# A completed block's rows ahead of the low part of the unit two further on, on VectorE in the second pass

## The chip, the core and the metric

The kernel runs on one core of a Trainium2 chip. The metric is the device time of one execution in microseconds, as the median of three runs. Five engines work side by side, each through its own list of instructions in order: TensorE (PE in the profile; its weight loads are PEld), VectorE (DVE), ScalarE (ACT), GpSimd (POOL), and SyncE (SP), which here issues DMAs. They wait for each other by semaphores.

## What is computed

The inputs are `x` (4096 x 128) and a matrix `adj` (4096 x 4096) with few entries that are not zero. Cut to what matters, the reference is

```python
h = relu(layernorm(x))
S = (h @ W_l) @ (h @ W_r).T
x = x + adj @ h + gamma * (softmax(S) @ h @ W_h @ W_g)
h = relu(layernorm(x))
xw = h @ weight
scale = sum(d_list * filt * d_list, axis=0)
x = x + adj @ (scale[:, None] * (adj @ xw)) + bias
```

The second half multiplies by `adj` twice: Y = adj @ xw, then Z = scale * Y, then adj @ Z. All of it is in 32-bit floats. A product is made of three faster ones: each operand is split into a high part (a copy of it in the type fp32r) and a low part (the operand less that copy), and high x high, high x low and low x high are summed.

## The kernel before

The 4096 rows are worked on in 8 blocks of 512. The first pass computes attention and `adj @ h` for all blocks and keeps `adj`, turned, in DRAM (`adjT`). The second pass, which the change touches, reads `adjT` again. It is a list of 28 visits, each to a block c and one half of the columns (0 or 1), with a kind: `y` (adds to Y), `z` (adds to the result) or `yz` (both from one reading). A visit has 8 units, so there are 224. A unit is a 128 x 1024 piece of `adjT`:

- SyncE loads four units with one DMA of 2 MB (`load2`, L288) into one of five buffers (`adj_raw` and `slots` in the trace). A buffer is free once the low part of the last of its former four units is done.
- ScalarE copies a unit into its high part (`high2`, L801), VectorE subtracts that from the unit for the low part (`low2`, L606). High and low go into a ring of four pairs of buffers, in this order: `qsplit`, `asplit`, `asplit`, `probT`. A pair is free once the unit four before is done on TensorE.
- TensorE multiplies: six matmuls for a unit of kind y (L1048 to L1050) or z (L1053 to L1055), twelve for yz (`unit2`).

At the end of 16 visits a block's sum is complete; there are eight ends for Y (kind y below, the list's numbers k = 0 to 7) and then eight for the result (kind z, k = 8 to 15). The ends k = 8 to 11 lie 16 units apart, those from k = 12 on come 8 units after the one before. With u for the number of units done by then, this happens:

- ScalarE takes the sum out of PSUM into `uT` (`take2`, L811). TensorE turns it with four transposes (`rows2`, L989), between unit u and unit u+1. The result is the block's 512 rows, as four tiles of 128 x 128 in one PSUM bank.
- Kind y: ScalarE writes the scaled rows' high part into `stat_hi` (`rows_high`, L821, four instructions), VectorE their low part into `stat_lo` (`rows_done`, L618, four instructions).
- Kind z: VectorE adds the block's old rows, which a DMA has brought into `xb`, and writes `hn` or `oT` (`rows_done`, L625, one instruction). ScalarE then stores the sum with four DMAs (`store`, L831).

There is no scheduler: the order on each engine is written out by these loops. In the second pass each engine goes through y, the number of a unit, and does what is due at y. On VectorE that is the low part of unit y+2, and the rows of the end at u = y−2; so the rows meet the low part of unit u+4. On ScalarE it is, in this order, the high part of unit y+2, `take2` of the end at u = y, `rows_high` of the end at u = y−1, `store` of the end at u = y−3. So ScalarE writes the high part of the rows ahead of the high part of unit u+4, and issues the store behind the high part of unit u+5 and ahead of that of u+6. Units count from 0 here: unit u is the first one behind the end.

Of the kernel before, what the change touches and what calls it, by code (L numbers as in the profile page):

```python
# [5 lines left out]
def preln_attention_graph_kernel(nc, x, adj, w_l, w_r, w_h, w_g, gamma, d_list, weight, filt, bias, out):  # L6
# [47 lines left out]
    done_at = {y: (m, kind, c) for m, (y, kind, c) in enumerate(DONE)}  # L54
# [4 lines left out]
    with ctx:  # L59
# [96 lines left out]
        def wait(eng, s, value):  # L156

            if value > 0:
                eng.wait_ge(s, value)


        def block_tiles(t3, c):

            h, cp = c // 4, c % 4
            return t3[:, HT * h:HT * (h + 1), :].rearrange("p (j k) d -> p k j d", k=4)[:, cp]
# [22 lines left out]
        def first_units(n):  # L188
            return [u for u in range(ONE) if first_cycle[u] == n]
# [8 lines left out]
        def second_units(n):  # L198


            if n < ONE:
                return [n - ONE]
            if n < ONE + TAIL_CYCLES:
                return [2 * (n - ONE), 2 * (n - ONE) + 1]
            return [n - ONE + TAIL_CYCLES]
# [198 lines left out]
        def _(dve):  # L404
# [31 lines left out]
            def x_norm(t0):  # L436

                for t in range(t0, t0 + 4):
                    nc.vector.tensor_scalar(xs[:, t, :], xs[:, t, :], xmom[:, 2, t:t + 1], xmom[:, 1, t:t + 1],
                                            ALU.subtract, ALU.mult).then_inc(norm_ok, 1)  # L440
                dve.wait_ge(norm_ok, 4 if t0 < HT else 8)
                nc.vector.tensor_scalar(xs[:, t0:t0 + 4, :], xs[:, t0:t0 + 4, :], 0.0, None, ALU.max).then_inc(relu_ok, 1)

            def key_low(g):
                dve.wait_ge(key_hi_ok, g + 1)
                cols = slice(512 * g, 512 * g + 512)
                ps = one[(2, 3, 6)[g % 3]]
                nc.vector.tensor_tensor(keyT_lo[:, cols], ps, keyT_hi[:, cols].bitcast(f32), ALU.subtract)\
                  .then_inc(keyT_done, 1)
# [34 lines left out]
            def score_move(n):  # L484
                b, v = n // GB, n % GB
                j, i = v // 2, v % 2
                dve.wait_ge(sco_raw, n + 1)
                if b > 0:

                    wait(dve, p_turned, GB * (b - 1) if j < 2 else GB * (b - 1) + 4)  # L490
                if b == 1 and v == 0:

                    dve.wait_ge(hT_raw, 8)
                    dve.wait_ge(stat_lo_ok, 4)
                nc.vector.tensor_scalar(slot[slot_of[b][j][i]], scores_of(n)[:, :], -1.0, None, ALU.mult, ALU.min,  # L495
                                        accum_out=pmin[:, v:v + 1]).then_inc(sco_out, 1)
                if i == 1:
                    dve.wait_ge(sco_out, n + 1)
                    g, c = b % 2, b // 2
                    if g == 0 and j == 0:  # L500
                        wait(dve, exp_ok, 16 * (c - 1))
                    nc.vector.tensor_reduce(nmax[:, c % 2, g, j:j + 1], pmin[:, 2 * j:2 * j + 2], AX.X, ALU.min)\  # L502
                      .then_inc(max_ok, 1)

            def turn(n):
                m = n // LU
                if n % LU == 0:
                    dve.wait_ge(adj_loaded[m % 2], 16 * NQ * (m // 2 + 1))
                if n >= NT:
                    dve.wait_ge(hi_ok, n - NT + 1)  # L510
                    dve.wait_ge(lo_pool, n - NT + 1)
                    dve.wait_ge(kept[n % NT], 16 * (n // NT))
                src = adj_in[m % 2].rearrange("p (a b s) -> p b a s", a=16, s=SQ)[:, 2 * (n % LU):2 * (n % LU) + 2]
                dst = turned[n % NT].rearrange("p (b a s) -> p b a s", b=2, s=SQ)
                nc.vector.transpose(dst, src).then_inc(adj_turned, 1)  # L515
# [30 lines left out]
            def rows_add(c):  # L546
                dve.wait_ge(rows_raw, c + 1)
                dve.wait_ge(att_ok, 2 * c + 1)
                r = xb_all[:, c % 2]
                nc.vector.tensor_tensor(r, misc[0].rearrange("p (j d) -> p j d", j=CT), r, ALU.add).then_inc(rows_ok, 1)  # L550
# [33 lines left out]
            def xw_low(c):  # L584
                dve.wait_ge(xw_hi_ok, c + 1)
                if c < BLOCKS - 1:
                    wait(dve, xw_kept, 32 * c)
                    hi, lo = xw_new[:, 0], xw_new[:, 1]
                else:
                    hi, lo = block_tiles(xw_hi, c), block_tiles(xw_lo, c)  # L590
                nc.vector.tensor_tensor(lo, misc[0].rearrange("p (j d) -> p j d", j=CT), hi.bitcast(f32), ALU.subtract)\
                  .then_inc(xw_lo_ok, 1)
# [15 lines left out]
            def rows_done(k):  # L608

                _, kind, c = DONE[k]  # L610
                dve.wait_ge(rows_raw, BLOCKS + k + 1)
                ps = misc[k % 2].rearrange("p (j d) -> p j d", j=CT)
                if kind == "y":
                    dve.wait_ge(z_hi_ok, k + 1)
                    hi, lo = block_tiles(stat_hi, c), block_tiles(stat_lo, c)
                    for j in range(CT):
                        t = HT * (c // 4) + c % 4 + 4 * j
                        last = nc.vector.scalar_tensor_tensor(lo[:, j], ps[:, j], scale[:, t:t + 1], hi[:, j].bitcast(f32),  # L618
                                                              ALU.mult, ALU.subtract)
                    last.then_inc(z_ok, 1)  # L620
                else:
                    i = k - 8
                    dve.wait_ge(xb_in[i % 2], 16 * NQ * 4 + 16 * (i // 2 + 1))
                    wait(dve, stored[i % 2], 16 * NQ * (i // 2))
                    nc.vector.tensor_tensor(outb[i % 2], ps, xb_all[:, i % 2], ALU.add).then_inc(out_ready, 1)  # L625

            for n in range(-TURN_AHEAD, CYCLES + 4):
                if 0 <= n < ONE:
                    score_move(n)
                turns = first_units(n + TURN_AHEAD)  # L630
                for u in turns[:1]:
                    turn(u)

                if n == 0:
                    x_norm(TILES - 4)
                if 3 <= n < 7:
                    key_low(n + 1)

                if n == 13:
                    dve.wait_ge(pe_setup, 3)  # L640
                    nc.vector.tensor_copy(wT[:, 2, :], misc[0][:, 0:D])
                    nc.vector.tensor_copy(scale[:, :], misc[0][:, D:D + TILES]).then_inc(products_ok, 1)
                if n == 15:
                    dve.wait_ge(pe_setup, 4)
                    nc.vector.tensor_copy(whg[:, :], misc[0][:, 2 * D:3 * D]).then_inc(products_ok, 1)
                if n < ONE + 17 and n >= 0:
                    c, at = n // 16 - 1, n % 16
                    if c >= 1 and at == 0:
                        xw_low(c - 1)
                    if 0 <= c < BLOCKS:  # L650
                        if at == 1:
                            coef_first(c)
                        if at == 2:
                            coef_second(c)
                        if at == 3:
                            att_add(c, 0)
                        if n in add_cycle:
                            rows_add(add_cycle[n])
                        if at == 10:
                            att_add(c, 1)  # L660
                        if at == 11:
                            norm_stats(c)
                        if at == 12:
                            norm_moments(c)
                        if at == 13:
                            norm_second(c)
                    if at == 7 and c + 2 < BLOCKS:
                        query_low(c + 2)
                if 0 <= n - TR_LAG < ONE:
                    prob_low(n - TR_LAG)  # L670
                for u in turns[1:]:
                    turn(u)
                for y in second_units(n):
                    if 0 <= y + 2 < TWO:
                        low2(y + 2)
                    if y - 2 in done_at:
                        rows_done(done_at[y - 2][0])

        @block.scalar
        def _(act):  # L680
# [467 lines left out]
```

## Time and profile before

| | us |
|---|---|
| median of 3 runs | 1092.99 |
| lowest and highest | 1092.27, 1093.29 |
| the profiled execution, as timed | 1092.39 |
| its span in the profile | 1090.6 |
| TensorE busy | 1056.0 (97%) |
| TensorE weight loads busy | 877.0 (80%) |
| VectorE busy | 840.8 (77%) |
| ScalarE busy | 720.4 (66%) |
| GpSimd busy | 331.4 (30%) |

The profile is of one execution. Its timed duration is 1.8 us over its span, the time around the first and the last instruction, and 0.6 us under the median. TensorE's granted clock averages 0.989 of full speed over the span and is 1.00 from 690 us to the end of the second pass's loads. Busy shares are means over stages with different limits; what an edit is worth is read from the stage that it is in. The second pass runs from some 738 us to the end.

### The profile page before, as it was taken

The numbers are of one execution on the slowest core, as the hardware profiler recorded it, in microseconds if no ns is written. First come the engines' busy times: TensorE is split into PE (matmuls) and PEld (weight loads), VectorE is DVE, ScalarE is ACT, GpSimd is POOL, SyncE is SP. The second block draws the span as 40 slices with busy tenths as digits, with TensorE's granted clock in tenths as the row PEclk, the third lists the DMA queues.
The fourth block names the chain that finished last, engine by engine and source line by source line (L and its number), as shares of the span: only waits on it lengthen the run. The fifth ranks groups of instructions, "written<-read, shape, count | busy, mean of one in ns | idle before, by whom it ended". The sixth has DMA issues, their size and how long they took to land.

```text
span 1090.6 us, 14834 instructions
## 1 busy us (share of the span) xinstructions
PE 1056.0 (97%) x5266; PEld 877.0 (80%) x5266; DVE 840.8 (77%) x1336; ACT 720.4 (66%) x1033; POOL 331.4 (30%) x151
## 2 busy tenths in 40 slices
PE   4799999999999999999999999999999999999998
PEld 3588888888888888888888888887878888887776
DVE  5868788788778878878788787778885666588886
ACT  4756667657666667666666756857884555577774
POOL 0454545545544545445445545101000000000000
PEclk7899999999999999999999999999999999999999
DMA  9368978968978879889789788787997776699991
GB/s 204 94 164 218 236 193 201 281 182 215 259 193 219 245 203 229 225 210 242 206 212 250 218 210 306 255 356 322 411 349 301 261 277 229 236 351 390 384 360 39
DMA packets 120729, 270.95 MB, mean 248 GB/s; under 512 B 8016, under 2 KB 94800, under 8 KB 113232
## 3 DMA queue, kind: packets, MB, share of 16 engines
q1 hardware_dynamic: 115760, 267.77, 80.0%
q10 hardware_dynamic: 4896, 2.23, 0.7%
q8 instruction: 42, 0.69, 0.3%
q14 instruction: 31, 0.25, 0.1%
HBM read 195.00 MB, written 74.97 MB: 248 GB/s over the span
## 4 chain that ended last, share of the span: by engine, by line
PE 82%; DVE 7%; ACT 5%; issue 3%; ACTq 1%; POOL 0%; DMA 0%; DVEq 0%
PE bank L941 15%; PE bank L953 10%; PE bank L966 5%; PE bank L968 5%; PE bank L981 5%; PE bank L983 5%; PE bank L967 5%; PE bank L982 5%; PE bank L1048 4%; PE bank L1050 4%; PE bank L1049 4%; PE bank L1053 4%; PE bank L1055 4%; PE bank L1054 3%; ACT asplit L801 1%
## 5 line engine op out<-in xcount | busy, mean ns | idle before, releaser
L366 POOL TENSOR_TENSOR asplit<-turned,asplit 128x1024 fp32r<-128x1024 f32 x128 | 306.5, 2395 | 321.3 <-ACT asplit L733 321.3
L742 ACT ACTIVATE probT<-bank 128x512 fp32r<-128x512 f32 x256 | 138.9, 595 | 191.7 <-PE bank L953 191.4
L495 DVE TENSOR_SCALAR_CACHE_REDUCE slots<-bank 128x1024 f32<-128x1024 f32 x128 | 156.4, 1222 | 107.0 <-PE bank L941 104.9
L941 PE MATMUL bank<-keys,qsplit 128*128 128x512 f32 x768 | 203.2, 401 | 6.3 <-DVE slots L495 4.9
L521 DVE TENSOR_TENSOR probT<-bank,probT 128x512 fp32r<-128x512 f32 x256 | 163.3, 678 | 25.4 <-ACT probT L742 24.0
L941 PEld LDWEIGHTS bank<-keys,qsplit 128*128 128x128 f32 x768 | 144.3, 192 | 37.6 <-DVE slots L495 3.0
L515 DVE STREAM_TRANSPOSE turned<-adj_raw 128x1024 f32<-128x1024 f32 x128 | 158.9, 1242 | 1.9 <-DMA adjT<-turned 1.6
L733 ACT ACTIVATE asplit<-turned 128x1024 fp32r<-128x1024 f32 x128 | 135.4, 1058 | 34.0 <-PE bank L983 33.3
L751 ACT ACTIVATE slots<-slots,small 128x1024 f32<-128x1024 f32 x128 | 147.7, 1154 | 4.0 <-DVE small L502 3.9
L953 PEld LDWEIGHTS bank<-ident,slots 128*128 128x128 f32 x1024 | 119.3, 140 | 18.1 <-ACT slots L751 1.4
L953 PE MATMUL bank<-ident,slots 128*128 128x128 f32 x1024 | 132.6, 272 | 1.0 <-ACT slots L751 1.0
L981 PE MATMUL bank<-asplit,stat_hi 128*128 128x512 f32 x256 | 111.0, 434 | 2.1 <-POOL asplit L366 2.1
L966 PE MATMUL bank<-probT,stat_hi 128*128 128x512 f32 x256 | 100.7, 393 | 1.0 <-DVE probT L521 1.0
L983 PE MATMUL bank<-asplit,stat_lo 128*128 128x512 f32 x256 | 101.1, 395 | 0.0
L982 PE MATMUL bank<-asplit,stat_hi 128*128 128x512 f32 x256 | 100.4, 392 | 0.0
L968 PE MATMUL bank<-probT,stat_lo 128*128 128x512 f32 x256 | 100.4, 392 | 0.0
L967 PE MATMUL bank<-probT,stat_hi 128*128 128x512 f32 x256 | 99.8, 390 | 0.0
L606 DVE TENSOR_TENSOR asplit<-slots,asplit 128x1024 fp32r<-128x1024 f32 x65 | 78.9, 1221 | 24.8 <-ACT asplit L801 24.2
L801 ACT ACTIVATE asplit<-slots 128x1024 fp32r<-128x1024 f32 x65 | 68.4, 1059 | 18.9 <-PE bank L1055 13.2
L606 DVE TENSOR_TENSOR asplit<-adj_raw,asplit 128x1024 fp32r<-128x1024 f32 x50 | 60.9, 1221 | 21.1 <-ACT asplit L801 20.2
L801 ACT ACTIVATE asplit<-adj_raw 128x1024 fp32r<-128x1024 f32 x50 | 52.7, 1058 | 15.3 <-PE bank L1055 12.8
L966 PEld LDWEIGHTS bank<-probT,stat_hi 128*128 128x128 f32 x256 | 48.2, 188 | 13.2 <-DVE probT L521 2.3
(156 smaller groups left out, 1783.2 us busy)
## 6 DMA issues: line engine op xcount, KB each, us to landing
adj_raw<-in_adj_dram SPq DMA_DIRECT2D x128, 512.0 KB, 8.6
adjT<-turned SPq DMA_DIRECT2D x128, 512.0 KB, 5.4
slots<-adjT SPq DMA_DIRECT2D x32, 2048.0 KB, 9.6
adj_raw<-adjT SPq DMA_DIRECT2D x24, 2048.0 KB, 9.6
xw_dram<-xw_new SPq DMA_DIRECT2D x14, 256.0 KB, 8.0
xb<-in_x_dram SPq DMA_DIRECT2D x32, 64.0 KB, 6.3
x_dram<-xb SPq DMA_DIRECT2D x8, 256.0 KB, 6.3
keys<-xw_dram SPq DMA_DIRECT2D x2, 1024.0 KB, 11.6
```

The costliest lines, as they stand in the source:

```text
L366: nc.gpsimd.tensor_tensor(a_lo[n % 2], turned[n % NT], a_hi[n % 2].bitcast(f32), ALU.subtract)\
L495: nc.vector.tensor_scalar(slot[slot_of[b][j][i]], scores_of(n)[:, :], -1.0, None, ALU.mult, ALU.min, accum_out=pmin[:, v:v + 1]).then_inc( ...
L515: nc.vector.transpose(dst, src).then_inc(adj_turned, 1)
L521: nc.vector.tensor_tensor(pT_lo[:, cols], pT_ps[:, cols], pT_hi[:, cols].bitcast(f32), ALU.subtract)\
L941: last = mm(sco_ps[:, 512 * f:512 * (f + 1)], a, k[:, col:col + 512], start=s, stop=e)
L953: last = tr(pT_ps[:, 512 * k + P * j:512 * k + P * (j + 1)], slot[slot_of[b][j][i]][:, col:col + P], ident[:, :])
L966: mm(pv_ps, stat_hi[:, t, :], hi, start=v == 0 and k == 0, stop=False)
L967: mm(pv_ps, stat_hi[:, t, :], lo, start=False, stop=False)
L968: last = mm(pv_ps, stat_lo[:, t, :], hi, start=False, stop=v == GB - 1 and k == 1)
L981: mm(acc_ps, stat_hi[:, t, :], hi, start=n % UNITS == 0 and k == 0, stop=False)
L982: mm(acc_ps, stat_hi[:, t, :], lo, start=False, stop=False)
L983: last = mm(acc_ps, stat_lo[:, t, :], hi, start=False, stop=n % UNITS == UNITS - 1 and k == 1)
```

## The change

In the second pass's loop of VectorE two statements change places: the call that finishes the rows of the end at u = y−2, and the low part of unit y+2.

```diff
                 for y in second_units(n):
+
+                    if y - 2 in done_at:
+                        rows_done(done_at[y - 2][0])
                     if 0 <= y + 2 < TWO:
                         low2(y + 2)
-                    if y - 2 in done_at:
-                        rows_done(done_at[y - 2][0])
```

Nothing else differs: the same instructions, the same buffers, the same semaphores. At the last end (u = 224) there is no low part behind the rows.

The first place is an end of kind y, on VectorE, at the second such end (k = 1). `asplit`, `probT` and `qsplit` are low parts of units; the row that writes `asplit<-slots` is that of unit u+4 before, and `stat_lo` are the rows. Before:

```order
L606 TENSOR_TENSOR qsplit<-adj_raw,qsplit 128x1024 [waits unit_done,hi_ok]
L606 TENSOR_TENSOR asplit<-adj_raw,asplit 128x1024 [waits unit_done,hi_ok]
L606 TENSOR_TENSOR asplit<-slots,asplit 128x1024 [waits unit_done,hi_ok]
L618 SCALAR_TENSOR_TENSOR stat_lo<-bank,scale,stat_hi 128x128 [waits z_hi_ok,rows_raw]
L618 SCALAR_TENSOR_TENSOR stat_lo<-bank,scale,stat_hi 128x128 x3
L606 TENSOR_TENSOR probT<-slots,probT 128x1024 [waits unit_done,hi_ok]
```

And changed:

```order
L606 TENSOR_TENSOR qsplit<-adj_raw,qsplit 128x1024 [waits unit_done,hi_ok]
L606 TENSOR_TENSOR asplit<-adj_raw,asplit 128x1024 [waits unit_done,hi_ok]
L618 SCALAR_TENSOR_TENSOR stat_lo<-bank,scale,stat_hi 128x128 [waits z_hi_ok,rows_raw]
L618 SCALAR_TENSOR_TENSOR stat_lo<-bank,scale,stat_hi 128x128 x3
L606 TENSOR_TENSOR asplit<-slots,asplit 128x1024 [waits unit_done,hi_ok]
L606 TENSOR_TENSOR probT<-slots,probT 128x1024 [waits unit_done,hi_ok]
```

The four instructions of the rows now stand ahead of the low part of unit u+4 (`asplit<-slots`), and the low part of u+5 (`probT`) comes one instruction further behind them.

The second place is an end of kind z, on VectorE, at k = 11. `oT<-bank,xb` is the addition, which the store waits for; `asplit<-adj_raw` ahead of it is the low part of unit u+4, `asplit<-slots` that of u+3. Before:

```order
L606 TENSOR_TENSOR asplit<-slots,asplit 128x1024 [waits unit_done,hi_ok]
L606 TENSOR_TENSOR asplit<-adj_raw,asplit 128x1024 [waits unit_done,hi_ok]
L625 TENSOR_TENSOR oT<-bank,xb 128x512 [waits stored1,xb_in1,rows_raw]
L606 TENSOR_TENSOR probT<-adj_raw,probT 128x1024 [waits unit_done,hi_ok]
L606 TENSOR_TENSOR qsplit<-adj_raw,qsplit 128x1024 [waits unit_done,hi_ok]
```

And changed:

```order
L606 TENSOR_TENSOR asplit<-slots,asplit 128x1024 [waits unit_done,hi_ok]
L625 TENSOR_TENSOR oT<-bank,xb 128x512 [waits stored1,xb_in1,rows_raw]
L606 TENSOR_TENSOR asplit<-adj_raw,asplit 128x1024 [waits unit_done,hi_ok]
L606 TENSOR_TENSOR probT<-adj_raw,probT 128x1024 [waits unit_done,hi_ok]
L606 TENSOR_TENSOR qsplit<-adj_raw,qsplit 128x1024 [waits unit_done,hi_ok]
```

The addition has moved ahead of the low part of unit u+4, and with it the wait for the load of `xb` and for an earlier store out of the same buffer (`stored1`).

## Rows read from the trace of the kernel before

**Rows 1.** Waits of TensorE's weight loads, 690 us to the end: total, times, longest.

```profile
PEld bank L1053 <- DVE qsplit L606: 6.4, 7, 1.4
PEld bank L1048 <- DVE probT L606: 3.8, 7, 0.6
...
PEld bank L1053 <- DVE probT L606: 0.6, 1, 0.6
```

**Rows 2.** Timeline around the y end k = 0: start, length, engine, line, instruction.

```profile
776.85 1.14 ACT L821 ACTIVATE stat_hi<-bank,scale 128x128 fp32r<-128x128 f32 x4 [0.26 <-PE bank L989]
...
778.97 1.23 DVE L606 TENSOR_TENSOR asplit<-slots,asplit 128x1024 fp32r<-128x1024 f32 x1 [1.12 <-ACT asplit L801]
...
779.20 0.19 PEld L1048 LDWEIGHTS bank<-asplit,keys 128*128 128x128 f32 x1
...
780.11 1.12 DVE L618 SCALAR_TENSOR_TENSOR stat_lo<-bank,scale,stat_hi 128x128 fp32r<-128x128 f32 x4
...
780.56 0.19 PEld L1048 LDWEIGHTS bank<-asplit,keys 128*128 128x128 f32 x1
...
781.14 1.22 DVE L606 TENSOR_TENSOR probT<-slots,probT 128x1024 fp32r<-128x1024 f32 x1
...
782.41 0.19 PEld L1048 LDWEIGHTS bank<-probT,keys 128*128 128x128 f32 x1 [0.54 <-DVE probT L606]
```

**Rows 3.** Timeline around the z end k = 11.

```profile
1038.03 0.60 PE L989 MATMUL bank<-ident,uT 128*128 128x128 f32 x4
...
1038.45 1.23 DVE L606 TENSOR_TENSOR asplit<-slots,asplit 128x1024 fp32r<-128x1024 f32 x1 [0.62 <-ACT asplit L801]
...
1039.59 1.22 DVE L606 TENSOR_TENSOR asplit<-adj_raw,asplit 128x1024 fp32r<-128x1024 f32 x1
...
1040.06 1.07 ACT L801 ACTIVATE probT<-adj_raw 128x1024 fp32r<-128x1024 f32 x1 [0.70 <-PE bank L1055]
...
1040.72 0.68 DVE L625 TENSOR_TENSOR oT<-bank,xb 128x512 f32<-128x512 f32 x1
...
1041.44 2.18 ACTq L831 DMA_DIRECT2D out_dram<-oT  x4
...
1043.67 1.06 ACT L801 ACTIVATE qsplit<-adj_raw 128x1024 fp32r<-128x1024 f32 x1 [2.54 <-PE bank L1055]
...
1044.76 1.23 DVE L606 TENSOR_TENSOR qsplit<-adj_raw,qsplit 128x1024 fp32r<-128x1024 f32 x1 [2.22 <-ACT qsplit L801]
...
1045.07 0.39 PE L1055 MATMUL bank<-probT,stat_lo 128*128 128x512 f32 x1
...
1046.04 0.19 PEld L1053 LDWEIGHTS bank<-qsplit,stat_hi 128*128 128x128 f32 x1 [1.00 <-DVE qsplit L606]
...
1047.55 0.39 PE L1053 MATMUL bank<-asplit,stat_hi 128*128 128x512 f32 x1
```

**Rows 4.** Chain of waits around the z end k = 10: start, length, what.

```profile
1016.52 0.02 DVEq L604
...
1017.26 0.69 DVE hn L625
```

**Rows 5.** Windows: length, busy time of each engine, clock, DMA share, GB/s.

```profile
970.00:1060.00 90.00, 86.98 (x386) 70.34 (x385) 74.48 (x67) 64.80 (x66) 0.00 (x0) 1.00 0.99 382
```

**Rows 6.** The line of the unit loads, L288: issue to landing.

```profile
DMA to landing us min/median/max: 7.7/9.6/12.9
```

**Rows 7.** Timeline: two late loads, and the first readers of what they bring.

```profile
1047.21 0.32 SPq L288 DMA_DIRECT2D adj_raw<-adjT  x1
1047.57 0.43 SPq L302 DMA_DIRECT2D xb<-x_dram  x1
...
1065.11 0.68 DVE L625 TENSOR_TENSOR oT<-bank,xb 128x512 f32<-128x512 f32 x1
...
1069.62 1.04 ACT L801 ACTIVATE asplit<-adj_raw 128x1024 fp32r<-128x1024 f32 x1
```

**Rows 8.** The line of the loads of `xb`, L302: issue to landing.

```profile
DMA to landing us min/median/max: 3.1/9.1/9.6
```

## The prediction

> **What bounds the kernel now.** I read the page first (TensorE busy for 1056.0 of 1090.6 us), then the waits of the second pass, from 690 us on, because only that pass holds the moved code. TensorE's weight loads wait there for VectorE at block ends: seven times for the low part in `qsplit`, 6.4 us in all, and seven times plus once for the low part in `probT`, 3.8 + 0.6 = 4.4 us [rows 1]. Those 15 waits are the sixteen block ends less the last, which has no low part behind it. TensorE is otherwise without a gap there, so each of these waits is on the path. Then I read the timeline around one end of each kind. A unit of six matmuls lasts 1.36 us (its first weight load at 779.20, the next unit's at 780.56 [rows 2]), 0.23 for each matmul; a low part takes VectorE 1.14 us from start to start (1038.45 to 1039.59 [rows 3]). VectorE is slower than TensorE only where a completed block's rows are put between its low parts, and ScalarE only where it stands still.
>
> Let u be the number of units done at a block end. The four transposes of the block's rows stand on TensorE between units u and u+1. The moved rows then stand on VectorE ahead of the low part of u+4 instead of behind it.
>
> **Ends of kind y (eight).** ScalarE writes the high part of the rows until 776.85 + 1.14 = 777.99 [rows 2], and only then takes the high part of unit u+4. VectorE stands idle 1.12 us, until the low part of u+4 can start at 778.97. The rows follow at 780.11 and take 1.03 us, so the low part of u+5 starts at 781.14 and ends at 782.36; the weight load of u+5 starts at 782.41 after 0.54 us of waiting [rows 2]. The rows are what makes it late, and they would fit into VectorE's idle time.
>
> Now: what the rows wait for is there at 777.99 (the transposes are older). Rows at 778.02, low part of u+4 at 778.02 + 1.03 = 779.05, which is 0.08 later than before; it ends at 780.27. Unit u+4 asks for it at 780.56 [rows 2]: 0.25 us of margin after 0.04 for the signal. Low part of u+5 at 779.05 + 1.14 = 780.19, ends 781.41, asked for at 780.56 + 1.36 = 781.92. The whole wait of 0.54 us goes. What is late next is low part u+6: 781.33 to 782.55, asked for at 783.28. Nothing.
>
> What a wait costs is a little less than its length, since the matmuls behind it catch up: at the z end the matmul before the wait starts at 1045.07; the seventh behind it would have started at 1045.07 + 0.23 + 1.36 = 1046.66 and does at 1047.55, 0.89 late behind a wait of 1.00 [rows 3]. Taking 0.11 off each of eight, the y ends give 4.4 − 0.9 = 3.5 us.
>
> **Ends of kind z (seven that have a wait).** Here the rows are one addition of 0.68 us, and what makes TensorE late goes over ScalarE: it stores the block with four DMAs, which wait for that addition (ended 1041.40, first DMA 1041.44); they take 2.18 us, the high part of u+6 starts at 1043.67 although its buffer has long been free, the low part at 1044.76, and the weight load at 1046.04 after 1.00 us [rows 3].
>
> Now: transposes over at 1038.03 + 0.60 = 1038.63, the low part of u+3 starts at 1038.45, so the addition starts behind it at 1039.59 instead of 1040.72: 1.13 us earlier, done at 1040.27. The low part of u+4 moves from 1039.59 to 1040.19 and ends at 1041.41; unit u+4 is asked for two units and more after the matmuls of 1040 (its place is 1045.07 + 0.23 − 2 × 1.36 = 1042.58), so that costs nothing. The low part of u+5 stands behind both in either order. If the store starts with the addition's end, at 1040.30, it is over at 1042.48, high part of u+6 at 1042.53, low part at 1043.62 to 1044.84, and unit u+6 finds it (1045.07). All of the wait goes. Late next is again the low part of u+7, asked for at 1046.4 and there by 1045.98. Nothing.
>
> **Does a store start while an activation runs?** The high part of u+5 starts on ScalarE at 1040.06 and runs 1.07 us [rows 3], so the store at 1040.30 would be issued beside it; in the trace of before no store was ever free to try. Bound from below: it has to wait for that activation's end, 1041.13, and comes 0.31 earlier than before; from above: the full 1.13. The nearest row is one of VectorE: its queue passed the wait of a later low part (L604) at 1016.52, while the rows ahead of it in the program started only at 1017.26 [rows 4]. A queue runs ahead of its engine there by more than an instruction. I take the upper end. The Trainium skill (Perfetto Trace Analysis, DVE / Act Engine Instruction, and DMA Instruction — HWDGE) says the same: a sequencer is ready for its next instruction once the compute instruction is in the wait queue, and a DMA's semaphore is waited for on the sequencer itself; the row of L604 agrees, and by the opposite rule the z ends would give 2.2 us.
>
> Seven waits of 6.4 us less 7 × 0.11 are 5.6. The longest is 1.4 [rows 1], 1.3 of delay against a shift of some 1.2, so I leave 0.1 of it: 5.5 us. At the lower bound 7 × 0.31 = 2.2 us.
>
> **What else is moved.** No DMA queue of SP changes its order; each load's trigger is the low part with number 3 modulo 4, never the displaced u+4 (u is a multiple of 8). The added wait is that the low part of u+4 now stands behind the wait for the block's old rows from memory (`xb`) too. The closest case is the load issued at 1047.57 for the addition of 1065.11; the slowest landing is 9.6 us, so it is there 7.9 us early [rows 7, 8]. The tail behind the last unit keeps its order.
>
> **Sum.** 3.5 + 5.5 = 9.0 us off the profiled execution's 1092.39 (span 1090.6 and 1.8 around it): 1083.4. The median shown is 1092.99, 0.6 higher, which gives 1084.0. I forecast 1084.0 us.
>
> **Rivals.**
> A. The store waits behind the activation: 3.5 + 2.2 = 5.7 us, 1087.3 on the median. For it: no row shows a store beside an activation. Against it: rows 4.
> B. The transfers become the bound of the z ends. For it: the DMA engines are 0.99 busy from 970 to 1060 at 382 GB/s [rows 5]. Five of the z waits lie there, some 4.5 us; without them the same bytes need 382 × 90 / 85.5 = 402 GB/s. Against it: the load issued at 1047.21 is first read at 1069.62, 22.4 us later, and the slowest landing is 12.9 [rows 6, 7], so 9.5 us can be lost before anyone waits, twice the gain there. If it came, the z ends would give nothing: 1089.5. The Trainium skill (DMA: Bandwidth & Descriptors, Specifications) sets the HBM limit of a core at about 358 GB/s and the fabric's at 435; the 382 of the trace is above the first, so the measurement decides, and by the second 402 still fits.
> C. Slower. At the y ends the margin of u+4 is 0.25 us. If the rows waited longer for their high part, or four small instructions at once after a wait took longer than 1.03, the low part of u+4 would come late and with it every later one of VectorE, which has only 1.36 − 1.14 = 0.22 us per unit to win back. It decides from a lateness of 0.25 + 0.43 = 0.7 us at each y end together with no gain at z. With 1.2 us, the length of one low part, the y ends cost 8 × (1.2 − 0.25 − 0.43) = 4.2 us: 1097.2. Against it: every start above is a measured one.
> D. The order does not matter, because another signal (the high parts) holds the same units: within 0.2% of before, 1092.5. For it: in both kinds ScalarE is the releaser that the idle notes of VectorE name. Against it: at the y end the low part of u+5 starts right behind the rows, with no idle time of VectorE noted ahead of it [rows 2].
>
> **How the numbers follow.** Forecast 68%, A 16%, B 6%, D 5%, C 3%, and 2% for a gain beyond 10 us. Around the forecast, the stores' own length (2.18 here, up to 0.35 more elsewhere to judge by the wait of 1.4) and the correction for catching up give 1082.6 to 1085.6. To leave out at most two in ten the range has to reach over A: 1082.4 to 1088.0. A change of under 0.2%, 2.2 us, can't be told from none. The forecast, A and B are faster by more, D is the same, C slower; with something for errors in all of them: faster 0.92, same 0.05, slower 0.03.
>
> **What would show it.** In the waits of the second pass, the 4.4 us on `probT` and the 6.4 us on `qsplit` gone or under 1 us; VectorE's idle time ahead of the low part of u+4 filled by the rows at the y ends; the first store some 0.25 us after the start of an activation, while it runs (A: at its end); the weight load of u+4 without a wait (C: with one); the loads' slowest landing under 20 us (B: near 22, and ScalarE waiting for a DMA). I am wrong if the waits move to another unit of the same block end with the same length.

## The result

The changed kernel takes 1082.06 us (median of 4 executions, 1080.37 to 1083.62). The kernel before, measured in the same job, takes 1092.74 (4 executions, 1092.27 to 1093.29). The ratio is 0.9902, with a 95% interval of 0.9887 to 0.9918: 10.7 us less, where 9.0 were forecast, and 0.3 us below the lower end of the stated range. In microseconds the interval is some 9 to 12, so the forecast gain lies at its edge. The profiled execution of the changed kernel took 1083.34 us, 9.05 less than the profiled one of before (1092.39), against 9.0 in the prediction's sum; 0.2 of it lies ahead of the second pass, as the next section shows. So there are two questions: whether the steps of the sum are what happened, and where the rest between 9 and 10.7 us is from.

The page of the changed kernel, its first lines (busy time and share of the span, instructions):

```profile
span 1081.5 us, 14834 instructions
...
PE 1051.6 (97%) x5266; PEld 878.0 (81%) x5266; DVE 842.8 (78%) x1336; ACT 721.4 (67%) x1033; POOL 331.4 (31%) x151
```

Each engine has the same instructions as before; the span is 9.1 us shorter. Line numbers behind the edit are one higher in the changed kernel (L802 is L801 of before, L832 is L831).

The waits of TensorE's weight loads from 680 us on (total, times, longest), which answer to [rows 1]:

```profile
PEld bank L1049 <- DVE asplit L606: 2.1, 3, 1.0
PEld bank L1049 <- DVE qsplit L606: 1.2, 2, 0.6
PEld bank L990 <- ACT uT L812: 1.1, 1, 1.1
```

The seven waits on `qsplit` at the z ends and the eight on `probT` at the y ends are gone, 10.8 us of them. The five that are left in the first two lines lie at 740 to 757 us, where the second pass starts and no block ends; they stood in the kernel before with the same lengths. The last is the wait for the last block's sum, in the tail, unchanged.

The first y end in the changed kernel (timeline; it answers to [rows 2]; this execution is 0.14 us ahead of that of before here):

```profile
776.49 1.22 DVE L606 TENSOR_TENSOR asplit<-slots,asplit 128x1024 fp32r<-128x1024 f32 x1 [0.62 <-ACT asplit L802]
777.96 1.13 DVE L618 SCALAR_TENSOR_TENSOR stat_lo<-bank,scale,stat_hi 128x128 fp32r<-128x128 f32 x4 [0.25 <-ACT stat_hi L822]
779.00 1.22 DVE L606 TENSOR_TENSOR asplit<-slots,asplit 128x1024 fp32r<-128x1024 f32 x1
780.13 1.22 DVE L606 TENSOR_TENSOR probT<-slots,probT 128x1024 fp32r<-128x1024 f32 x1
```

```profile
780.39 0.19 PEld L1049 LDWEIGHTS bank<-asplit,keys 128*128 128x128 f32 x1
...
781.75 0.19 PEld L1049 LDWEIGHTS bank<-probT,keys 128*128 128x128 f32 x1
```

The rows' high part is ready at 777.84 (776.70 + 1.14). The rows stand in VectorE's idle time, from 777.96 instead of 780.11. The low part of u+4 starts at 779.00 and ends at 780.22; its unit's first weights are loaded at 780.39, the slot they would have had anyway (1.36 behind the unit before). The low part of u+5 comes at 780.13 instead of 781.14, and the weights of u+5 are loaded at 781.75 without a wait.

The first z end in the changed kernel (timeline; it answers to [rows 3], which shows another z end with the same pattern):

```profile
965.30 1.22 DVE L606 TENSOR_TENSOR asplit<-slots,asplit 128x1024 fp32r<-128x1024 f32 x1 [0.62 <-ACT asplit L802]
...
966.45 0.68 DVE L625 TENSOR_TENSOR hn<-bank,xb 128x512 f32<-128x512 f32 x1
...
966.91 1.07 ACT L802 ACTIVATE probT<-adj_raw 128x1024 fp32r<-128x1024 f32 x1 [0.70 <-PE bank L1056]
...
967.05 1.22 DVE L606 TENSOR_TENSOR asplit<-adj_raw,asplit 128x1024 fp32r<-128x1024 f32 x1
967.16 1.94 ACTq L832 DMA_DIRECT2D out_dram<-hn  x4
...
969.15 1.06 ACT L802 ACTIVATE qsplit<-adj_raw 128x1024 fp32r<-128x1024 f32 x1 [1.17 <-PE bank L1056]
...
970.24 1.23 DVE L606 TENSOR_TENSOR qsplit<-adj_raw,qsplit 128x1024 fp32r<-128x1024 f32 x1 [0.84 <-ACT qsplit L802]
```

The addition follows the low part of u+3 directly and ends at 967.13. The store's first DMA is issued at 967.16, 0.25 us after ScalarE began the high part of u+5 and while it runs (to 967.98). The store ends at 969.10, the high part of u+6 starts at 969.15, 2.24 behind the start of that of u+5; before it was 3.61 (1040.06 to 1043.67 [rows 3]).

### The profile page after: what moved, and what is told of

Read it like the earlier page. It is cut to its first block, busy times and chain, and to the rows that moved or that the text cites. A ratio compares the mean times of both kernels' runs of the same rounds, so it can differ in the third digit from the quotient of the medians.

```text
span 1081.5 us, 14834 instructions
## 1 busy us (share of the span) xinstructions
PE 1051.6 (97%) x5266; PEld 878.0 (81%) x5266; DVE 842.8 (78%) x1336; ACT 721.4 (67%) x1033; POOL 331.4 (31%) x151
## 4 chain that ended last, share of the span: by engine, by line
PE 91%; DVE 4%; ACT 2%; issue 1%; POOL 0%; DMA 0%; ACTq 0%; DVEq 0%
PE bank L942 15%; PE bank L954 10%; PE bank L1054 5%; PE bank L1056 5%; PE bank L1055 5%; PE bank L967 5%; PE bank L969 5%; PE bank L982 5%; PE bank L984 5%; PE bank L968 5%; PE bank L983 5%; PE bank L1049 5%; PE bank L1051 5%; PE bank L1050 5%; PE bank L1000 1%; PE bank L990 1%
## 5 line engine op out<-in xcount | busy, mean ns | idle before, releaser
L802 ACT ACTIVATE asplit<-slots 128x1024 fp32r<-128x1024 f32 x65 | 68.4, 1059 | 18.9 <-PE bank L1056 13.2
L802 ACT ACTIVATE asplit<-adj_raw 128x1024 fp32r<-128x1024 f32 x50 | 52.7, 1059 | 15.4 <-PE bank L1056 12.8
```

## Second pass and start, apart

Both questions need the span cut in two. The second pass begins in every kernel with the same wait, of 0.60 us, for the first low part (in the trace of before at 740.19). What lies behind it is the second pass, what lies ahead of it is shared by all kernels of the first table, whose code there is the same.

| kernel | first wait at, us | from there to the end, us | waits at y ends | waits at z ends |
|---|---|---|---|---|
| before | 740.19 | 350.4 | 4.4 | 6.4 |
| before, again (none_again) | 737.13 | 351.3 | 4.4 | 7.1 |
| changed | 740.00 | 341.5 | 0 | 0 |
| changed, again (both_again) | 736.92 | 342.5 | 0 | 1.0 |
| rows early at y ends only (y_only) | 737.04 | 347.6 | 0 | 6.8 |
| rows early at z ends only (z_only) | 737.38 | 344.9 | 4.3 | 0 |

The right-hand columns are the edit. The column of the start differs by 3 us between executions of one and the same program.

## Experiments

### Each half alone, and both kernels again

One edit in the loop of VectorE, with `'y'` for y_only and `'out'` for z_only:

```diff
+                    early = y - 2 in done_at and done_at[y - 2][1] == 'y'
+                    if early:
+                        rows_done(done_at[y - 2][0])
                     if 0 <= y + 2 < TWO:
                         low2(y + 2)
-                    if y - 2 in done_at:
+                    if y - 2 in done_at and not early:
                         rows_done(done_at[y - 2][0])
```

> The rows stand ahead of the low part at the eight ends of kind y only, behind it at the ends of kind z. By the prediction's terms: 3.5 us less than before, the waits on probT gone, the seven waits on qsplit unchanged at 6.4 us. Rival: the two kinds are not independent (a later z end starts from another state of the ring), and it gives under 2 or over 5 us.

> The rows stand ahead of the low part at the ends of kind z only. By the prediction's terms: 5.5 us less than before, the waits on qsplit gone, the eight waits on probT of 0.54 us each unchanged. Rival: as for the other half, under 4 or over 7 us. If the excess of the gain comes from the ends of kind z (earlier stores), this kernel gains 7 and y_only 3.5.

> The changed kernel once more. Its four executions lay in two groups (1080.4 and 1080.8, 1083.3 and 1083.6 us), the profiled one in the upper, 9.05 us under the profiled one of before, as forecast. Theory S: the two groups come from the start of the kernel, where TensorE's granted clock rises, and have nothing to do with the edit: the kernel before has them too, and against it this one is 9.0 us faster within a group. Rival E: the edit itself gives about 12 us in some executions and 9 in others, and the kernel before stays within 1092.3 to 1093.3.

> The kernel before, under a name of its own, so that it gets as many executions as the changed one, with a granted clock for each. Theory S: some executions near 1089.5 us at a mean clock 0.002 higher. Rival E: all within 1092 to 1093.5.

Measured, against 18 executions of before (1091.61 us, 1090.08 to 1094.14): y_only 1088.99 (ratio 0.9968, 0.9954 to 0.9982), z_only 1084.80 (0.9939, 0.9925 to 0.9952), both 1082.04 (0.9911, 0.9897 to 0.9925), none 1090.83 (0.9991, 0.9981 to 1.0002).

The halves are independent: each removes its own waits and leaves the other kind's as they were. From the table: 341.5 us is the second pass without any wait at a block end; y ends in the old order add 344.9 − 341.5 = 3.4 (forecast 3.5), z ends in the old order add 347.6 − 341.5 = 6.1 (forecast 5.5). Their sum, 9.5, lies between the 8.9 and 9.8 us that both together add in before and none_again. The ratios agree with less precision: 3.5 us (2.0 to 5.0) and 6.7 us (5.2 to 8.2).

The kernel before also has both starts, so theory S holds in that the 3 us of the start are not the edit's doing. It does not hold in that there are two neat groups: the executions of before fill the range from 1089 to 1094, and in the trace of spread_before (below) the second pass starts between the two, at 738.63. Rival E falls.

### What the clock does at the start

Windows of 10 us of the start, in before (columns: window and length, busy time of each engine, granted clock as a share of 2.4 GHz, DMA share, GB/s):

```profile
30.00:40.00 10.00, 7.41 (x32) 5.83 (x31) 7.99 (x13) 6.68 (x13) 1.97 (x1) 0.83 0.42 63
40.00:50.00 10.00, 6.64 (x32) 4.91 (x31) 8.90 (x16) 9.40 (x16) 4.22 (x2) 1.00 0.23 91
50.00:60.00 10.00, 7.93 (x27) 6.21 (x26) 5.12 (x9) 3.77 (x6) 7.53 (x4) 0.66 0.17 69
```

and in none_again, the same program:

```profile
30.00:40.00 10.00, 7.89 (x41) 5.89 (x39) 7.99 (x13) 6.66 (x14) 1.75 (x1) 1.00 0.36 58
40.00:50.00 10.00, 6.83 (x24) 5.05 (x25) 8.70 (x16) 9.39 (x15) 4.44 (x2) 0.84 0.25 99
50.00:60.00 10.00, 8.27 (x43) 6.88 (x43) 7.33 (x11) 6.15 (x11) 7.38 (x4) 0.99 0.24 93
```

In before the clock is at its lower level from about 52 to 59 us, 0.66 on average from 50 to 60; in none_again it is 0.99 there. In none_again it falls too, but sooner, from about 47 to 50 us, where TensorE has little to do. From 44 to 52 us TensorE is busy for 3.5 of 8 us in before and for 4.1 in none_again. What it does behind that stretch goes at either level of its clock. The chain of waits of before there:

```profile
53.67 0.43 PE bank L982
54.10 0.43 PE bank L983
54.53 0.43 PE bank L981
...
55.81 2.56 PE bank L941 x6
58.37 0.43 PE bank L966
...
60.07 0.87 PE bank L953 x8
```

and of none_again:

```profile
53.63 0.24 PE bank L981
54.10 0.23 PE bank L983
54.33 1.36 PE bank L941 x6
57.06 0.87 PE bank L953 x8
```

A matmul of 512 columns takes 0.43 us at the lower level (1.2 GHz) and 0.23 at the upper (2.4 GHz); six score matmuls take 2.56 against 1.36. By the next group of turns (60.07 against 57.06) it is 3.0 us, and that stays to the end: 740.19 − 737.13 = 3.1. What makes one execution take the one course and the next the other is open. The test is whether without such a gap the late fall still comes.

```diff
+            def warm(ps, count):
+                for _ in range(count):
+                    tr(ps[:, 0:P], ident[:, :], ident[:, :])
...
                 if n == GB:
                     pe.wait_ge(keyT_done, 8)
+                    warm(misc[0], 16)
...
                 c, g, b = unit_of(n)
+                if n == 0:
+                    warm(misc[0], 10)
                 pe.wait_ge(lo_pool, n + 1)
```

warm_all has, besides, 3, 3 and 12 such transposes ahead of the first three groups of turns, 16 ahead of the first queries and 6 behind them. warm_before is warm_all with VectorE's order of before.

> The changed kernel, and TensorE does transposes of the identity into an unused bank while it waits at 44 to 52 us: 16 ahead of the scores of unit 8, 10 ahead of the first unit of adj. Theory: the start has two courses because TensorE stood idle there and the granted clock then either stays at the upper level or falls to the lower (1.2 GHz) until about 59 us, which costs 3 us by 60 us; kept busy it doesn't fall, the mean is that of the better course, 1081 us, in every execution, and the spread under 1 us instead of 3. Rival: the course is set earlier (20 to 35 us, where the records differ too), or by something outside the kernel: both groups stay, at 1081 and 1083.5.

> As warm_mid, and more such transposes in the waits from 10 to 24 us (3, 3 and 12 ahead of three groups of turns, 16 ahead of the first queries, 6 behind them). In all traces the clock is at the lower level from about 13 to 31 us, and the first queries and 18 score matmuls, some 6 us, run in it. Theory: kept busy, these run at the upper level, and 2 to 3 us more are gained over warm_mid, 1078.5 us. Rival: work there waits for VectorE and ScalarE anyway, or the clock does not stay up: no more than 0.5 us, or a loss where the transposes themselves delay a group of turns.

> The order of the kernel before on VectorE, with the transposes that keep TensorE busy at the start (as in warm_all). The start then has one course, so the difference to warm_all is the move alone, free of the start's spread. By the prediction's sum: 1077.4 + 9.0 = 1086.4 us, 9.7 at most where the stores are long. If the move gave 10.7, as the first comparison of medians had it, 1088.

Measured: warm_mid 1081.39 us (4 executions, 1081.15 to 1081.79; ratio 0.9901, 0.9886 to 0.9915), warm_all 1077.37 (4, 1077.16 to 1077.44; 0.9863, 0.9848 to 0.9878), against 1092.42 of before (7). The spread of 3 us has shrunk to 0.6 and 0.3, and warm_all's clock is at the upper level in every window of the start:

```profile
10.00:20.00 10.00, 6.23 (x51) 5.28 (x49) 7.87 (x36) 6.45 (x16) 0.00 (x0) 1.00 1.14 211
20.00:30.00 10.00, 6.83 (x32) 5.09 (x33) 7.49 (x24) 7.16 (x13) 3.62 (x2) 1.00 1.13 209
...
50.00:60.00 10.00, 10.00 (x54) 8.43 (x54) 7.05 (x12) 5.61 (x9) 6.62 (x4) 1.00 0.55 159
```

Its second pass begins at 733.22 us and takes 342.3 us; that of warm_mid begins at 737.36, within 0.5 us of the earliest start above (736.92). So a clock that stays up at 52 us is worth the 3 us of the start's spread, and the transposes at 10 to 24 us bring another 4.1 us, more than I expected. 2.1 of them are there when the 18 score matmuls end (28.84 us against 30.97 in warm_mid), 4.1 when the next six start (29.83 against 33.89), which wait for VectorE; why VectorE is 2 us more ahead is not followed here.

warm_before takes 1087.28 us (12 executions, 1085.68 to 1090.24; ratio 0.9965, 0.9954 to 0.9975). Its spread has not shrunk. The three executions above 1089 us have a mean clock of 0.994 to 0.997, which suggests that the clock fell in them, but no trace shows it. The profiled one has a mean clock of 1.00 and still takes 1087.66, 2.0 above the lowest, so not all of the spread is the clock's. The nine without those three have a median of 1086.7. The difference to warm_all is 9.9 us with all twelve and 9.3 with the nine (the four executions of warm_all are from another job); 10.7 is not reached. In its trace the second pass takes 352.5 us, longer than in any other, and the waits of its z ends add up to 8.3:

```profile
PEld bank L1063 <- DVE qsplit L606: 8.3, 7, 1.8
PEld bank L1058 <- DVE probT L606: 3.8, 7, 0.6
```

### The stores

The z ends' waits were 6.4, 6.8, 7.1 and 8.3 us in four profiled executions with the old order there, and 0, 0, 0.7, 0.9 and 1.0 in five with the new (changed, z_only, warm_mid, warm_all, both_again). The reason is in the stores' own lengths, each from the start of the first of its four DMA instructions on ScalarE's queue to the end of the fourth. Two of the seven in warm_before (timeline of ScalarE):

```profile
965.04 3.01 ACTq L831 DMA_DIRECT2D out_dram<-hn  x4
```

```profile
1012.38 2.90 ACTq L831 DMA_DIRECT2D out_dram<-hn  x4
1015.33 1.06 ACT L801 ACTIVATE qsplit<-slots 128x1024 fp32r<-128x1024 f32 x1 [3.35 <-PE bank L1065]
```

| kernel | seven stores' lengths, sum, us | z waits, us | difference |
|---|---|---|---|
| before | 14.64 | 6.4 | 8.2 |
| y_only | 15.01 | 6.8 | 8.2 |
| none_again | 15.29 | 7.1 | 8.2 |
| warm_before | 16.54 | 8.3 | 8.2 |

In the old order each further microsecond of a store is a microsecond of TensorE, and a store of 8.2 / 7 = 1.2 us is the longest that would not be felt; the new order moves that by 1.13 to 2.3 us, so that a store of usual length is hidden and a long one is not. In both_again one was long (timeline):

```profile
963.84 1.07 ACT L802 ACTIVATE probT<-adj_raw 128x1024 fp32r<-128x1024 f32 x1 [0.70 <-PE bank L1056]
964.09 3.35 ACTq L832 DMA_DIRECT2D out_dram<-hn  x4
967.48 1.06 ACT L802 ACTIVATE qsplit<-adj_raw 128x1024 fp32r<-128x1024 f32 x1 [2.58 <-PE bank L1056]
```

```profile
969.86 0.19 PEld L1054 LDWEIGHTS bank<-qsplit,stat_hi 128*128 128x128 f32 x1 [1.04 <-DVE qsplit L606]
```

3.35 − 2.3 = 1.05 against a wait of 1.04. The other long stores in the new order fit too: 3.22 us in warm_all left a wait of 0.91, 2.50 and 2.84 in warm_mid left 0.16 and 0.50. (2.46 in the changed kernel makes one weight load 0.1 late, which its list of waits leaves out.) The test is to break the store up on ScalarE (`store` then takes the numbers of the quarters that it issues, and waits for the addition ahead of the first):

```diff
-                    if y - 3 in done_at:
-                        store(done_at[y - 3][0])
+                    for q in range(NQ):
+                        if y - 3 - q in done_at and y - 3 - q < TWO:
+                            store(done_at[y - 3 - q][0], [q])
+                    if y - 3 == TWO:
+                        store(done_at[TWO][0], range(NQ))
```

> The order of the kernel before, but ScalarE issues the four DMAs of a finished block's store one at a time, one behind each of the high parts of units u+5 to u+8, instead of all four behind that of u+5 (the last block's stay together). Theory (the prediction's chain at the ends of kind z: addition, four store DMAs of 2.2 us, high part of u+6, low part, TensorE): the block of 2.2 us is gone from the chain, so the seven waits on qsplit (6.4 to 7.1 us) vanish with no move on VectorE at all; from the second pass's start to the end it takes as long as with the move at the ends of kind z only, 344.9 us against 350.4 and 351.3 before; the eight waits on probT of 0.54 us stay. Rival (it is the addition's place on VectorE itself that delays the low parts): the waits on qsplit stay at over 4 us.

> The changed kernel with the store's DMAs spread in the same way. In one profiled execution of the changed kernel a store took 3.35 us instead of about 2 and left one wait of 1.0 us at a z end; in the other none was left. Theory: with the spread stores no length of a store DMA reaches TensorE, so no wait at a z end in any execution; 341.5 us from the second pass's start to the end, as in the execution without that wait, and at most 0.5 us gained in the median over the changed kernel. Rival: the spread DMAs make later high parts late and waits of some tenths come up at other units.

Measured: spread_before 1085.61 us (4 executions, 1085.31 to 1085.71; ratio 0.9938, 0.9923 to 0.9953), spread_both 1082.13 (1080.58 to 1083.35; 0.9902, 0.9886 to 0.9919). The second pass takes 345.1 and 341.5 us. In spread_before, with nothing moved on VectorE, the waits at the z ends are gone and those at the y ends are as they were:

```profile
PEld bank L1052 <- DVE probT L606: 3.8, 7, 0.6
...
PEld bank L1057 <- DVE probT L606: 0.6, 1, 0.6
```

Its second pass of 345.1 us is that of z_only, 344.9. So it was the store between two high parts on ScalarE, and not the addition's place between two low parts, that TensorE waited for. Spread on top of the change, it brings nothing that the median shows, as expected; the profiled execution has no wait at a block end. spread_both keeps the start of the kernel before, and its spread of 2.8 us.

### How far ahead the rows can go

The prediction put the margin at the y ends at 0.25 us. rows_earlier spends it: the rows stand ahead of the low part of u+3, one more unit early.

```diff
-                    if y - 2 in done_at:
-                        rows_done(done_at[y - 2][0])
+                    if y - 1 in done_at:
+                        rows_done(done_at[y - 1][0])
```

> The changed kernel with the rows one low part earlier still, ahead of that of unit u+3. The prediction's margin at the y ends, by the same working: the rows' high part is there at 777.96 in the trace of the changed kernel, so the low part of u+3 would start at 779.0 instead of 776.5 and end at 780.2, and unit u+3 asks for it at 779.03: a wait of 1.2 us at each of the eight y ends, 1.1 of delay each, 8 to 9 us in all, so that the whole gain of the change is given back: 1090 to 1092 us. At the z ends the addition waits for the transposes only, 0.2 us behind the place of the low part, and no wait comes up. Rival: the ring holds enough in advance that TensorE doesn't notice, and the time stays at 1082.

Measured: 1091.29 us (10 executions, 1089.61 to 1092.61) against 1091.67 of before (23), ratio 0.9995 (0.9986 to 1.0005). The whole gain is given back: the second pass takes 350.7 us (350.4 before). Waits of the weight loads:

```profile
PEld bank L1049 <- DVE asplit L606: 8.8, 7, 1.3
PEld bank L1054 <- DVE asplit L606: 1.2, 1, 1.2
```

and VectorE at the first y end (timeline):

```profile
774.62 1.23 DVE L606 TENSOR_TENSOR qsplit<-slots,qsplit 128x1024 fp32r<-128x1024 f32 x1
777.95 1.12 DVE L618 SCALAR_TENSOR_TENSOR stat_lo<-bank,scale,stat_hi 128x128 fp32r<-128x128 f32 x4 [2.10 <-ACT stat_hi L822]
778.99 2.35 DVE L606 TENSOR_TENSOR asplit<-slots,asplit 128x1024 fp32r<-128x1024 f32 x2
```

VectorE stands 2.10 us ahead of the rows, whose high part ScalarE has ready at the same time as ever. The low part of u+3 starts at 778.99, 2.5 late, and eight weight loads wait 10.0 us in all; at the z ends nothing waits. This is rival C's mechanism, one place further on: the price, 350.7 − 341.5 = 9.2 us, is a little over the 8 to 9 that were worked out, and the changed order escapes it by the margin.

### All together

Changed order, spread stores, busy start:

> The changed order, the spread stores and the busy start together. If they add up: 1077.4 less at most 0.3 for a now and then long store, 1077.2 us, and no wait of TensorE at a block end in the profiled execution.

Measured: 1077.34 us (4 executions, 1077.11 to 1080.09), ratio 0.9876 (0.9862 to 0.9890). No wait at a block end in the profile. It is not faster than warm_all (1077.37): the stores' spreading is not to be seen in the median. One of four executions was 3 us slower than the others, and in the profiled one the clock's mean from 20 to 30 us is 0.83 and the second pass begins at 734.12, 0.9 later than in warm_all: the transposes do not hold the clock up in every execution. What decides that here is open. Both are 14 to 15 us faster than the kernel before.

## Why the prediction was right or wrong

**The bottleneck.** Right where the edit acts: the 15 waits at block ends were the price, and all 15 went. That TensorE was otherwise without a gap was not so; five more waits, 3.3 us in all, stand at the start of the pass, in both kernels.

**Ends of kind y.** Right in place and size: no new wait, 3.4 us against 3.5. The margin was smaller than forecast: the low part of u+4 is done 0.17 us ahead of its unit's weight load, where the prediction's own times leave 0.29. The rows start 0.12 us behind the end of their high part (777.84 to 777.96), and the prediction had taken 0.03. That rows one place earlier cost all of the gain, rows_earlier showed.

**Ends of kind z.** The mechanism was right: the addition releases the store, the store holds the high part of u+6. z_only removes these waits from VectorE's side, spread_before from ScalarE's. One of the two steps that failed is the size of this term, 5.5 us. It took the store's length from one execution of before, and that one had the shortest stores of the four with that order: 6.4 us of waits where the others had 6.8, 7.1 and 8.3. The mean of the four is 7.15; less 7 × 0.11 that is 6.4 us, and 0.5 on average stays with the new order, which leaves 5.9. That the profiled executions differed by 9.05 us, so near to 9.0, is in part luck: that of before has the shortest stores of its order, in that of the changed kernel no wait was left, and in both the clock falls late at the start. I read the one execution's longest store (2.53) as a bound, when stores of up to 3.35 us occur.

**The store beside an activation.** Right, and now in rows: 967.16 within 966.91 to 967.98. Rival A falls. By the Trainium skill (Perfetto Trace Analysis, DMA Instruction — HWDGE) a DMA's semaphore is waited for on the sequencer, which is free for its next instruction only once all the descriptors have been generated. The trace agrees in both directions: the store starts while the engine computes, and the next activation starts 0.05 us after the store's last DMA, never beside the four.

**The transfers.** Rival B did not come. From 970 to 1060 us they moved 382 GB/s before. In the changed kernel it is 395 from 961 to 1051 us, with a DMA share of 1.01, against the 402 that the prediction worked out. Even so no load took over 13.1 us to land (12.9 before), and ScalarE waited for none.

**The median and the range.** This is the other step that failed, and the larger one. I took the profiled execution's distance to the median, 0.6 us, for all that executions differ by, since the three shown lay within 1.0 us. Over the jobs, before has 63 executions (the 11 of none_again among them) from 1088.98 to 1094.14 with a median of 1091.75, and the changed kernel 9 with a median of 1082.04: 9.7 us. So of the 1.9 us between the forecast of 1084.0 and the measured 1082.06, 1.2 is the base (1092.99 where 1091.75 is usual) and 0.7 the gain. The comparison of the result shows the same: all four executions of before in the first comparison lie above 1092.2, where 38 of the 63 lie below. Of its 10.7 − 9.0 = 1.7 us, 1.0 is that those four executions lie above what the kernel before usually takes. Of the other 0.7 the stores explain 0.4, by the traces; the last 0.3 is less than the medians are certain by. A range that left 1.6 us below the forecast had no term for the spread of executions: five of the nine of the changed kernel lie below its end of 1082.4 and four within it, so on which side the median fell was also chance. In particular the trace of before showed the granted clock at 0.66 on average from 50 to 60 us and TensorE idle ahead of it, which was no part of the change but was a part of the number.

## What to carry to other kernels

When work has to be put into a full engine's order, put it where that engine stands idle anyway, and work out the instant at which its last input is there: one place earlier than the changed order gave back all nine microseconds here, one place later cost three and a half at the ends of kind y. Ask of each wait on a helper engine what that engine's own queue was doing: the waits of the z ends went as well with nothing moved on VectorE, once the four DMA issues no longer stood in a row on ScalarE. A size that is read from one execution is one draw; where it rests on the length of DMA issues or on the clock at the start, three agreeing times do not bound it.

## What was not expected of the hardware

- Four DMA issues in a row from ScalarE, each a quarter of a block, took from 1.79 to 3.35 us, and single ones 0.32 to 1.94 us. What lengthens them is open. In the ten traces with four in a row, the stores of k = 14 took 1.79 to 1.81, those of k = 13 1.83 to 1.89 but for one of 2.84 (warm_mid); all others over 2.3 us are earlier. In the trace of before the DMA engines are 1.00 busy from 1054 to 1060 us and 0.37 from 1060 to 1065, ahead of the store of k = 13.
- TensorE's clock took one of several courses in the first 60 us, for the same program: lower level from about 52 to 59 us (before) or from 47 to 50 (none_again), worth 3.0 us. With the idle stretches of TensorE filled with transposes whose results nobody reads, it stayed at the upper level from 10 us on in warm_all's trace, and the kernel was 4.7 us faster (1082.04 to 1077.37). It does not do so in every execution (the trace of best; the slower executions of warm_before suggest it).
- The mean granted clock of an execution does not tell the courses apart: executions of the kernel before at a mean of 0.995 took 1092.3 to 1093.5 us, those at 0.990 took 1089.0 to 1091.6. One reason is to be seen in spread_before: its windows from 10 to 40 us show 1.00, and yet two matmuls of 512 columns start 0.42 us apart at 22.21 and 22.63, which is the lower level. The clock's records are missing there, and the distance of the matmuls shows the level.
